# Attention on one core: the place of the maxima in TensorE's half step

### What is the reference?

```python
q, k, v = jnp.split(qkv, 3, axis=-1)             # 16 heads, dh = 8, S = 2048
scores = jnp.einsum('bhqd,bhkd->bhqk', q, k) / jnp.sqrt(jnp.float32(dh))
attn = jax.nn.softmax(scores, axis=-1)
ctx = jnp.einsum('bhqk,bhkd->bhqd', attn, v)
```

### What does the change do?

In each half step the maxima matmuls are issued ahead of the two score matmuls, where they stood between the scores and the values. Nothing else differs; no instruction is added or taken away.

```diff
             for i in range(STEPS):
                 for half in range(2):
+                    if i + LEAD < STEPS:
+                        maxima_half(i + LEAD, half)
                     scores(i, 2 * half)
                     scores(i, 2 * half + 1)
-                    if i + LEAD < STEPS:
-                        maxima_half(i + LEAD, half)
                     if i >= 2:
                         weigh_values(i - 2, half)
```

### What did one profiled run look like?

How to read it: one execution, slowest core, us unless ns; L and a number is a source line. 1 busy time by engine, 2 the same in 40 slices (tenths; PEclk the granted TensorE clock), 3 DMA queues, 4 the chain that set the end, 5 groups by cost and what they waited for, 6 DMA issues and landing times.

```text
span 1155.5 us, 23333 instructions
## 1 busy us (share of the span) xinstructions
PE 1068.1 (92%) x8385; PEld 456.9 (40%) x8385; DVE 895.3 (77%) x1413; ACT 814.0 (70%) x1484; POOL 338.9 (29%) x790
## 2 busy tenths in 40 slices
PE   5979999979999989999999999999999989899990
PEld 2412222212222212222222354444444454799990
DVE  3689999979999979999999954433334879756565
ACT  2669999969999979999999855433334566255553
POOL 1377653243222342222322201000000001556762
PEclk9879999989999989999999999999999979999995
DMA  3313321051100322100200026000000001567764
GB/s 116 138 37 79 81 59 41 12 89 35 36 21 22 66 44 40 31 13 24 50 22 23 21 76 249 19 19 19 18 18 18 19 19 43 160 192 241 235 189 125
DMA packets 61062, 79.73 MB, mean 69 GB/s; under 512 B 28226, under 2 KB 39466, under 8 KB 60434
## 3 DMA queue, kind: packets, MB, share of 16 engines
q1 hardware_dynamic: 47986, 62.55, 18.7%
q0 software_dynamic: 10208, 13.45, 5.0%
q10 hardware_dynamic: 2758, 2.28, 0.7%
HBM read 60.83 MB, written 17.37 MB: 68 GB/s over the span
## 4 chain that ended last, share of the span: by engine, by line
PE 59%; DVE 25%; DMA 6%; ACT 4%; issue 3%; POOL 2%; SPq 1%; ACTq 0%; DVEq 0%; POOLq 0%
DVE mx L1099 21%; PE PS L1656 12%; PE PS L1793 9%; PE PS L1783 9%; PE PS L1639 7%; PE PS L1986 7%; PE PS L1624 4%; PE PS L1996 3%; DMA m_dram<-m_turned 2%; PE PS L1552 1%; PE PS L1558 1%; DMA big<-m_dram 1%; ACT ctx_sb L834 1%; ACT xnT L834 1%; POOL late L720 1%
## 5 line engine op out<-in xcount | busy, mean ns | idle before, releaser
L1099 DVE TENSOR_REDUCE mx<-PS 128x1 f32<-128x1024 f32 x512 | 585.3, 1210 | 19.2 <-PE PS L1624 18.8
L1639 PE MATMUL PS<-big 59*128 59x512 bf16 x1024 | 209.8, 392 | 12.3 <-DMA big<-m_dram 12.3
L1624 PE MATMUL PS<-big 56*128 56x512 bf16 x1024 | 203.3, 385 | 9.0 <-DVE mx L1099 8.6
L834 ACT ACTIVATE xnT<-PS 128x512 f32<-128x512 f32 x340 | 182.1, 596 | 21.7 <-PE PS L1639 13.0
L834 ACT ACTIVATE xn<-PS 128x512 f32<-128x512 f32 x340 | 182.1, 596 | 19.7 <-PE PS L1639 11.0
L834 ACT ACTIVATE ctx_sb<-PS 128x512 f32<-128x512 f32 x344 | 184.1, 597 | 13.8 <-PE PS L1639 5.1
L661 POOL TENSOR_SCALAR m_top<-mx 128x1 f32<-128x1 f32 x256 | 72.4, 287 | 359.8 <-DVE mx L1099 359.2
L1229 DVE TENSOR_TENSOR ctx_sb<-big,PS 128x512 f32<-128x512 f32 x128 | 87.8, 687 | 115.5 <-PE PS L1793 70.4
L886 ACT ACTIVATE big<-PS,col_sb 128x512 f32<-128x512 f32 x128 | 87.8, 687 | 123.2 <-PE PS L1783 113.1
L720 POOL DMA_INDIRECT late<-xn_dram,gate_p x47 | 54.5, 1160 | 309.0 <-DVE gate_p L1430 271.2
L1639 PEld LDWEIGHTS PS<-big 59*128 59x128 bf16 x1024 | 55.4, 93 | 225.0 <-ACT xn L834 61.4
(11 more groups left out here) (252 smaller groups left out, 1044.9 us busy)
## 6 DMA issues: line engine op xcount, KB each, us to landing
big<-in_w_in SPq DMA_DIRECT2D x47, 512.0 KB, 4.6
o_dram<-o_sum SPq DMA_DIRECT2D x32, 256.0 KB, 2.0
big<-parts_dram POOLq DMA_DIRECT2D x42, 128.0 KB, 4.6
w_bufs<-in_w SPq DMA_DIRECT2D x16, 256.0 KB, 2.7
big<-in_w_out SPq DMA_DIRECT2D x2, 2048.0 KB, 12.6
w_bufs<-o_dram SPq DMA_DIRECT2D x6, 512.0 KB, 7.1
big<-parts_dram SPq DMA_DIRECT2D x62, 48.0 KB
big<-m_dram SPq DMA_DIRECT2D x128, 3.0 KB
```

What stands on the lines that cost most here:

```text
L834: nc.scalar.activation(probs[i % SLOTS][:, r, :], PS[:, SB + n % SLOTS, :], ACT.Exp, scale=DH ** -0.5).then_inc(exp_done, 1)
L1099: v.tensor_reduce(mx[:, b % 2, 2 * u + half:2 * u + half + 1], PS[:, MB + 2 * half:MB + 2 * half + 2, :].rearrange("p b n -> p (b n)"), AX ...
L1624: mm = pe.matmul(PS[:, MB + 2 * half + k, :], q_all[rows_of, h, t * P:(t + 1) * P], k_all[rows_of, h, half * CH:(half + 1) * CH], start=Tr ...
L1639: pe.matmul(PS[:, SB + n % SLOTS, :], k_all[rows_of, h, at:at + P], q_all[rows_of, h, qc * CH:(qc + 1) * CH], start=True, stop=True).then_ ...
```

### How long did it take before?

| quantity | value |
|---|---|
| median of 3 runs | 1161.65 us (1159.8 to 1163.22) |
| the profiled execution's own time | 1157.29 us |
| its span in the profile | 1155.5 us |
| mean granted TensorE clock | 0.966 |
| TensorE busy | 1068.1 us, 92% |
| VectorE busy | 895.3 us, 77% |
| ScalarE busy | 814.0 us, 70% |
| VectorE's reductions of maxima (L1099) | 585.3 us in 512, idle before them 19.2 us |
| score matmuls (L1639) | 1024 in number, idle before them 12.3 us |

### Did it help?

New time over old: 1.0051, so slower.

| | before | after |
|---|---|---|
| median | 1160.79 us (1158.52 to 1163.22, 6 runs) | 1167.37 us (1163.61 to 1168.06, 6 runs) |
| ratio after to before | | 1.0051, 95% interval 1.0033 to 1.0068 |
| the profiled execution | 1157.29 us | 1167.52 us |
| its span | 1155.5 us | 1165.7 us |
| mean granted TensorE clock | 0.966 | 0.962 |

The kernel became slower by 6.6 us, half a per cent.

What follows compares the result with a forecast made beforehand. VectorE and TensorE were taken to set the pace, both about 18.3 us per pair of blocks; copy waits of 6.4 us at most, less perhaps 0.5 slack and about 1 at stops, gave +5 us: 1166.5 us, range 1160 to 1172.

Steps and rivals of the forecast that it cites:

- The wait grows by 0.22 us, 29 times: TensorE's wait for ScalarE's copy of the sums: from 0.4 to about 0.6 us, 29 times, 6.4 us at most.
- From the last scores to the released values it is 2.13 us, whatever stands between: Copy follows the last scores' exponentials; last scores to released values stay 2.13 us apart, whatever TensorE issues between.
- Which maxima leave the shadow of the wait: The following half's maxima, 0.22 us from 425.44 to 425.66, no longer fit between scores and values and come behind the wait.
- VectorE takes as long as TensorE, and its slack takes 0.5 us of the loss: Both engines need about 18.3 us per pair of blocks; VectorE's slack takes perhaps 0.5 us of TensorE's 6.4 us loss.
- Stops for the rows of maxima give back 1 us: At the few stops for late maxima rows, TensorE has maxima issued before it stops, which gives back about 1 us.
- The sum: Whole kernel: 6.4 us at most from the copy waits, less perhaps 0.5 and about 1 us, gives +5 us.

### Why was the prediction right, and which of its steps missed?

The prediction was 1166.5 us, slower by 4.9 us through a longer wait for ScalarE's copy; the measured medians are 1160.79 and 1167.37 us, ratio 1.0051.

**The main cause.** Once in two blocks TensorE must wait for ScalarE to copy the weighted sums out of their bank. That makes a ring of work: released values, next scores, fourteen further halves of 1.12 us, last scores, their exponentials, the copy, the next release. With maxima ahead of the scores, the scores after the release start 0.80 us behind the values instead of 0.57, and ScalarE, which had gone on without a gap, idles 0.36 us there. Around the ring that is 0.80 + 14 x 1.12 + 2.12 = 18.6 us instead of 0.57 + 14 x 1.12 + 2.13 = 18.4; the traces have 18.59 and 18.37. Without its wait for the copy TensorE takes the same 17.98 us for two blocks in both orders (18.37 - 0.39 and 18.59 - 0.61), so the whole difference lies in that wait. Two runs that moved the maxima of a single half bear this out: ahead of the last scores they cost 0.29 us for two blocks, in the half that waits for the copy nothing.

With the copy cut from 512 to 32 columns both orders have 18.28 us and take 584.8 us from first to last copy, against 594.70 and 589.23 with the whole copy. That alone does not show the cause, because VectorE sets the pace at 18.28 us and hides the difference. But behind a long stop of TensorE (it waits 5 to 7 us for the rows of maxima to arrive), where VectorE does not yet hold TensorE up, these two kernels take 17.96 and 18.19 us for two blocks, and the ring gives just that: 0.57 + 14 x 1.12 + 1.73 and 0.80 + 14 x 1.12 + 1.72 us. So the changed order costs time only in the wait for the copy: the traces show it with the whole copy and with the short one.

**The wait grows by 0.22 us, 29 times.** Right in size: the waits went from 0.39 to 0.61 us each and from 11.3 to 17.7 us in total, 6.4 us as forecast. From first to last copy the loop grew by 5.5 us only: of the 29 distances between copies that hold such a wait, 26 grew by about 0.22 us, one did not (18.62 and 18.59 us), and the two over the long stops for the rows of maxima changed by -0.54 and +0.31 us.

**From the last scores to the released values it is 2.13 us, whatever stands between.** Right in both orders (2.13 and 2.12 us), but not whatever stands between: with the old order put back in the half of the last scores alone it was 2.28 us (539.15 to 541.43), because those scores then came before ScalarE could take them. The Trainium skill's page PSUM — Partial Sum Buffer, section Engine vs sequencer instructions, says that matmuls start and complete in program order. The trace agrees: no matmul of the following half starts ahead of the values that wait 0.61 us.

**Which maxima leave the shadow of the wait.** The shadow is the time from last scores to released values, which passes whatever TensorE does in it. Here a step missed. The prediction named those of the half after the last scores (425.66 us in the trace of before), and said that TensorE filled the time up to the released values with values, scores and maxima. It left out the maxima that stand right behind the last scores, 0.22 us after 424.31:

```profile
424.53 0.41 PE L1624 MATMUL PS<-big 56*128 56x512 bf16 x2
```

The ones it named stand between last scores and released values in either order. With maxima put first in that half alone, the distance between copies stayed at 18.36 us; with them put first in the half before, ahead of the last scores, it rose to 18.66 us and the kernel took 1.0093 of before. It is the maxima of the last scores' own half that move out. Both pairs of maxima take the same 0.22 us, so the sum did not suffer; that was luck.

**VectorE takes as long as TensorE, and its slack takes 0.5 us of the loss.** Missed in size. VectorE was recorded busy for 200.00 of 200 us before, but also with the short copy, where two blocks took 0.09 us less. Its own pace is therefore 18.28 us, and the ring through the copy already set the pace before the change at 18.37. VectorE absorbed nothing: the full 0.22 us appeared in the distance.

**Stops for the rows of maxima give back 1 us.** Near in size, cause not shown: the distances over the two long stops went from 27.50 to 26.96 and from 25.55 to 25.86 us, 0.2 us less in all, although each holds a wait that is 0.22 us longer, so about 0.7 us came back. But these stops vary by more than that: over the six kernels with the whole copy the first took 26.68 to 27.50 us and the second 24.97 to 26.88. Whether the maxima issued ahead of the stop gave anything back is open.

**The sum.** It came out near in part by luck: +4.9 us was forecast, the loop in the traces grew by 5.5 and the medians by 6.6. The wait was right, the 0.5 us of slack was nothing, and the 1 us at the stops was 0.7.

**Left out of the prediction: ScalarE's narrow slack.** It decides whether the loss can be mended in one place. With the old order put back only in the half of the last scores, TensorE's wait for the copy fell to 9.3 us in total, but the second score of that half waited for an exponential, the half took 1.35 instead of 1.12 us, and the kernel still took 1.006 of before. In this loop scores that came earlier than ScalarE could take them won little (0.07 of 0.22 us), and scores that came later cost their whole delay, outside the wait for the copy.

**What stays open.** Medians differ by 6.6 us and the loop by 5.5 us; the remaining 1.1 us is less than the spread of the runs of either kernel (over 4 us) and was not traced to a cause. The whole-kernel ratios of the four kernels with one half in another order also lie 0.2 to 0.4% above what their loops show; the largest such gap is 1.0084 with the old order in the waiting half, where the loop is 4.8 us (0.42%) longer. Restoring the order over many halves in front of the copy was not tried.

### What carries over to other kernels?

Where an in-order engine waits for another once per period, follow the ring through that wait and ask on which side of it each moved instruction falls; the plain cycle of the loop may stay the same while the ring grows. Here three engines were all near the pace: a delay of the scores cost in full, and a gain was cut off by the next engine's limit, ScalarE's exponentials in one run and VectorE's 18.28 us in two others. A cheap test for such a ring is to shrink the one instruction that is waited for under both orders. But if the difference between them goes with it, ask first whether another engine now sets the pace and hides it; look at a stretch where that engine does not hold the ring up, as behind the long stops here.

### What did the runs show that was not expected?

A recorded busy share of 100% did not mean that VectorE set the pace. The reductions are recorded with a mean of 1210 ns while they follow each other at 1.13 to 1.14 us, so small gaps disappear; 200.00 us busy of 200 stood in the rows both at 18.37 and at 18.28 us for two blocks.

Maxima put first in the half of the last scores alone cost more (0.29 us per two blocks) than the same order in all sixteen halves (0.22 us), since there the maxima also waited 0.07 us for VectorE.

With the short copy the two orders took the same time over the whole loop (584.84 and 584.80 us) and yet were 0.23 us apart for two blocks behind a long stop: VectorE's pace hid what the order still cost TensorE.
